# GpSimd's wide weight operations as four pieces each, in a decoder layer on eight cores

**Profile.** One profiled execution on the slowest core, in us unless ns is written; L12 is line 12 of the kernel. 1 busy time (PEld: TensorE's weight loads), 2 busy tenths in 40 slices (PEclk: granted clock), 3 DMA queues, 4 the chain that ended last, 5 costly groups with the idle time before them and its releaser, 6 DMA issues.

```text
span 136.2 us, 2167 instructions; the slowest of 8 cores (132.9 to 136.2 us)
## 1 busy us (share of the span) xinstructions
PE 108.0 (79%) x835; PEld 75.6 (55%) x835; DVE 102.9 (76%) x167; ACT 46.8 (34%) x125; POOL 50.3 (37%) x50
## 2 busy tenths in 40 slices
PE   5699894699999696039906979986998999999950
PEld 2197461478786263028605877875866555558530
DVE  5824899969869489988999975739397768899741
ACT  3010512430456014022522255775683222342300
POOL 7200069234190799957999000000002121222021
PEclk9999888758888888755875588888888888888887
DMA  4998999999998988000200634720200000000011
GB/s 124 239 235 232 237 373 318 304 177 257 241 248 174 215 252 292 8 0 33 106 0 0 166 110 93 256 95 23 114 0 5 0 0 0 0 0 2 0 34 34
DMA packets 7341, 17.02 MB, mean 125 GB/s; under 512 B 1072, under 2 KB 3728, under 8 KB 7332
## 3 DMA queue, kind: packets, MB, share of 16 engines
q1 hardware_dynamic: 7332, 16.89, 46.2%
HBM read 13.63 MB, written 0.24 MB: 102 GB/s over the span
## 4 chain that ended last, share of the span: by engine, by line
PE 39%; DVE 28%; DMA 19%; ACT 4%; SPq 3%; issue 3%; POOL 1%; POOLq 0%; DVEq 0%; ACTq 0%
PE ps L302 35%; DMA raw<-in_w_gate 8%; DMA floor_b<-floor_rows 5%; DVE mparts L1026 4%; DVE nmx L1022 4%; PE ps L305 4%; DMA qst<-qparts 4%; DVE nmx L1014 4%; DVE nmx L1005 3%; DVE hs L932 3%; ACT prob L782 2%; DMA floor_rows<-floorT 2%; DVE prob L1034 1%; DVE wsc L895 1%; DVE qparts L994 1%
## 5 line engine op out<-in xcount | busy, mean ns | idle before, releaser
L1005 DVE TENSOR_REDUCE nmx<-ps 112x2 f32<-112x750 f32 x16 | 14.5, 931 | 5.7 <-PE ps L302 5.6
L302 PE MATMUL ps<-warm 128*128 128x512 bf16 (+1 forms) x47 | 16.0, 465 | 1.8 <-DVE warm L942 1.4
L782 ACT ACTIVATE prob<-ps 125x448 f32<-125x448 f32 x24 | 12.9, 542 | 9.5 <-PE ps L302 9.3
L1034 DVE SCALAR_TENSOR_TENSOR prob<-prob,floor_b 125x1344 f32<-125x1344 f32 x8 | 12.3, 1552 | 3.8 <-DMA floor_b<-floor_rows 3.8
L1226 POOL TENSOR_SCALAR rstd<-mv 112x1 f32<-112x1 f32 x4 | 0.9, 225 | 35.1 <-DVE mv L926 35.1
L302 PE MATMUL ps<-kst,qst 96*112 96x375 bf16 x32 | 10.4, 423 | 1.6 <-DMA qst<-qparts 1.3
L302 PE MATMUL ps<-qst,kst 99*125 99x112 bf16 x96 | 10.8, 249 | 0.9 <-ACT prob L782 0.7
L302 PEld LDWEIGHTS ps<-qst,kst 99*125 99x125 bf16 x96 | 9.0, 161 | 2.3 <-ACT prob L782 1.7
L1241 POOL TENSOR_TENSOR raw<-wt,wsc 128x1408 f32<-128x1408 f32 x3 | 8.3, 2781 | 4.3 <-DVE wt L887 4.2
L305 PE MATMUL ps<-identb,mparts 112*24 112x112 bf16 x4 | 1.0, 249 | 11.2 <-DVE mparts L1026 11.2
L1248 POOL TENSOR_TENSOR wt<-raw,wsc 128x1408 f32<-128x1408 f32 x3 | 7.8, 2588 | 3.7 <-DVE wsc L903 3.6
(11 more groups left out here) (169 smaller groups left out, 252.9 us busy)
## 6 DMA issues: line engine op xcount, KB each, us to landing
scan<-in_scan SPq DMA_DIRECT2D x6, 484.0 KB, 10.9
kst<-kparts SPq DMA_DIRECT2D x12, 187.5 KB, 9.7
prob<-in_scan SPq DMA_DIRECT2D x4, 484.0 KB, 9.1
floor_b<-floor_rows SPq DMA_DIRECT2D x4, 437.5 KB
kparts<-in_scan SPq DMA_DIRECT2D x2, 484.0 KB, 10.0
raw<-in_w_gate SPq DMA_DIRECT2D x1, 704.0 KB, 11.4
raw<-in_w_up SPq DMA_DIRECT2D x1, 704.0 KB, 13.3
raw<-in_w_down SPq DMA_DIRECT2D x1, 704.0 KB, 14.4
```

What stands on the lines that cost most here:

```text
L302: return nc.tensor.matmul(o, l, r, start=start, stop=stop)
L782: nc.scalar.activation(prob[i][:, c, :], bank[4 + g % 2][0:KP, 0:G * N], ACT.Exp, scale=SCALE, accum_out=wsum[b][:, g:g + 1]).then_inc(exp ...
L1005: nc.vector.tensor_reduce(nmx[b][:, half, 1, first:first + 2], ps[0:N, at * 512:(at + 2) * 512].rearrange("p (j k) -> p j k", j=2)[:, :, 0 ...
L1034: nc.vector.scalar_tensor_tensor(out=prob[i][:], in0=prob[i][:], scalar=1.0, in1=fl, op0=ALU.min, op1=ALU.max).then_inc(clip_ok[i], 1)
```

**Starting point.**

| what | value |
|---|---|
| time, median of 3 runs | 139.72 us (139.69 to 143.16) |
| span of the profiled execution, slowest core | 136.2 us |
| TensorE busy | 108.0 us (79%) |
| VectorE busy | 102.9 us (76%) |
| GpSimd busy | 50.3 us (37%), 50 instructions |
| ScalarE busy | 46.8 us (34%) |
| chain that ended last | TensorE 39%, VectorE 28%, transfers 19% |
| of it VectorE L1026, L1022, L1014 | 4%, 4%, 4% |

**Reference program.**

```python
x = layernorm(x + attn(x, Wq, Wk, Wv, Wfc, bfc, gamma, beta))
x = layernorm(x + cross_attn(x, ctx, Wq, bq, Wk, bk, Wv, bv, Wo, bo))   # 16 heads, 375 keys
x = layernorm(x + ffn(x, w_gate, w_up, w_down))                         # 256 -> 704 -> 256

def fp4_quant_dequant(x):              # blocks of 16 along the last dim
    xb = x.reshape(shape[:-1] + (shape[-1] // 16, 16))
    scale = max(max(abs(xb)) / 6.0, 1e-12)
    xn = xb / scale
    idx = searchsorted(_MID, abs(xn))
    return _GRID[idx] * sign(xn) * scale
def ffn(x, w_gate, w_up, w_down):
    h = silu(fp4_linear(x, w_gate)) * fp4_linear(x, w_up)
    return fp4_linear(h, w_down)       # fp4_linear rounds both x and w
```

**Change tried.** Six operations in the source are split: each 128x1408 operation of GpSimd becomes four of 352 columns, and the last part of the keys two of 375. The semaphore is incremented by the last piece, as before by the whole; there is no wait between the pieces of one operation. In all there are 11 wide operations and two of the keys.

```diff
 def split_keys(b):
     pool.wait_ge(keys_mid, b + 1)
-    nc.gpsimd.tensor_tensor(kparts[b][:, 2], krest[b], kparts[b][:, 1], ALU.subtract).then_inc(keys_low, 1)
+    for m in range(DK):
+        last = nc.gpsimd.tensor_tensor(kparts[b][:, 2, m], krest[b][:, m], kparts[b][:, 1, m], ALU.subtract)
+    last.then_inc(keys_low, 1)
...
+def quarters():
+    return [(slice(q * WCOLS // 4, (q + 1) * WCOLS // 4), slice(q * WBLK // 4, (q + 1) * WBLK // 4)) for q in range(4)]
 def weight_grid(w):
...
-    nc.gpsimd.tensor_tensor(blocks(wt0[w % 2][:]), blocks(raw[w][:]), wide(wsc[w][:, WBLK:], 128), ALU.mult).then_inc(w_grid, 1)
+    for cols, blks in quarters():
+        last = nc.gpsimd.tensor_tensor(blocks(wt0[w % 2][:, cols]), blocks(raw[w][:, cols]), wide(wsc[w][:, WBLK:][:, blks], 128), ALU.mult)
+    last.then_inc(w_grid, 1)
 def weight_round(w):
...
-        nc.gpsimd.tensor_scalar(t1, t1, LEAST, None, ALU.max).then_inc(pool_limit, 1)
+        for cols, _ in quarters():
+            last = nc.gpsimd.tensor_scalar(t1[:, cols], t1[:, cols], LEAST, None, ALU.max)
+        last.then_inc(pool_limit, 1)
         pool.wait_ge(pool_limit, 1)
-    nc.gpsimd.tensor_tensor(t0, t1, t0, ALU.add).then_inc(pool_added, 1)
+    for cols, _ in quarters():
+        last = nc.gpsimd.tensor_tensor(t0[:, cols], t1[:, cols], t0[:, cols], ALU.add)
+    last.then_inc(pool_added, 1)
     pool.wait_ge(pool_added, w)
-    nc.gpsimd.tensor_tensor(t0, t1, t0, ALU.subtract).then_inc(pool_round, 1)
+    for cols, _ in quarters():
+        last = nc.gpsimd.tensor_tensor(t0[:, cols], t1[:, cols], t0[:, cols], ALU.subtract)
+    last.then_inc(pool_round, 1)
 def weight_out(w):
     pool.wait_ge(w_round, 1) if w == 0 else pool.wait_ge(pool_round, w)
-    rescale(128, raw[w][:], wt0[w % 2][:], wsc[w][:, 0:WBLK]).then_inc(w_quant, 1)
+    for cols, blks in quarters():
+        last = rescale(128, raw[w][:, cols], wt0[w % 2][:, cols], wsc[w][:, blks])
+    last.then_inc(w_quant, 1)
```

**Predicted.** The prediction took VectorE's small SBUF operations waiting for GpSimd, and TensorE waiting for them, as the bound. Added piece costs of 0.6, 2.1 and 1.3 us made 4.0, less perhaps 0.3 of slack: 143.4 us, range 139.8 to 145.0.

**Effect.** Change in run time: -7.0%.

The kernel takes 129.78 us (median of 4 runs, 128.98 to 130.69), against 139.7 us before: a ratio of 0.930, 95% interval 0.920 to 0.941. The forecast was 143.4 us, and slower. In some executions one die of this chip runs a few per cent slower; ratios leave those runs out, so in the experiments a ratio can differ from the quotient of two medians, and where no ratio is given the fastest runs are compared.

The account below looks back on a forecast made before the run.

Parts of the forecast that it names:

- these waits bound the stage: Between 51 and 73 us, six VectorE waits for GpSimd, 2.38 to 3.11 us each, lie on the chain that ended last.
- back-to-back work on GpSimd isn't interrupted: At seams between GpSimd pieces VectorE gets no turn; each four pieces hold it off like one long operation.
- The pieces' own cost: On GpSimd, each further piece adds 0.14 us: 0.43 per wide operation, 0.14 per key split, 4.0 us on the path.
- The way to the other side: VectorE does get in at the pieces' seams, giving about 130 us; faster by over 2% had chance 0.17.
- Its main term: If VectorE gets in at seams, the six waits of 16 us in all shrink to about 0.5 us each.
- Its term for hs: If VectorE gets in at seams, the normalization's hs operations end 2 us sooner.

**Why the prediction was wrong.**

The main cause of the result: VectorE's small operations wait for GpSimd only until its running instruction ends, and they do get in at the seam to the next (where one ends and the next begins), though the records of GpSimd's instructions overlap there by 0.04 us. Pieces of 352 columns cut the longest of these operations, 0.16 us of it work, from 3.11 to 0.96 us, and the 20 operations of 112x8 that stand between the score products and the turn of the maxima from 17.4 to 7.2 us in sum (medians of the cores). With pieces only in the stage of the scores, and everything earlier whole, the kernel took 129.66 us (ratio 0.920, interval 0.910 to 0.931), the whole gain; with pieces of twice the length everywhere the longest small operation took 1.70 us on the median core and the fastest run 132.56 us, between the 138.68 of the kernel before and the 127.49 with late pieces of 352 columns, measured together. A faster TensorE clock is not the cause: cores with a mean granted clock of 0.77 to 0.79 in both profiles went from 136.1 to 127.0 us.

- **That these waits bound the stage was right.** Before, the 112x8 operations L1014, L1022 and L1026 made up some 12% of the chain that ended last, and the six of them that waited ended within 0.05 us of a GpSimd operation. The Trainium skill, SBUF — State Buffer, section "Who interferes with whom", says that a VectorE instruction with two SBUF inputs contends with a GpSimd instruction that reads SBUF, and that the one that issues first has the shared ports for its whole instruction while the other fully blocks. The trace agrees: L1026, with both inputs in SBUF, took 2.55 us against a whole operation and 0.73 against a piece.
- **The step that failed: "back-to-back work on GpSimd isn't interrupted".** From it four pieces were taken to hold VectorE off like one long operation, which left only their cost, 3.7 us slower; the kernel became 9.9 us faster. The step came from one seam, where an operation of the normalization, hs (L932, 112x256), had stood for 4.14 us over two GpSimd operations. That reading was true, on all eight cores, but it did not hold for the 112x8 operations in the stage of the scores; why hs was passed over stays open. The trace of the kernel before had the other case too, later and on four cores. Timeline of core 2 of the kernel before:

```profile
37.79 2.59 POOL L1248 TENSOR_TENSOR wt<-raw,wsc 128x1408 f32<-128x1408 f32 x1 [3.60 <-DVE wsc L903]
39.09 1.54 DVE L994 CAST qparts<-hT 128x448 bf16<-128x448 f32 x1
40.34 1.41 POOL L1292 TENSOR_TENSOR vs<-x1s,rows 112x512 f32<-112x512 f32 x1
```

  L1292 starts 0.04 us before L1248 ends, with no gap, just as at the other seam. Yet the cast L994, waiting since 39.09, ended at 40.63, long before L1292 (41.75), and L1292 took 1.41 us where it takes 1.27 us on core 0: it had let the cast go first. In the kernel after, every 112x8 operation that had stood 0.1 us or longer at a seam got in there; four that had come only 0.05 or 0.06 us before a seam waited for the next.
- **The pieces' own cost was about right and didn't count.** 0.43 us for each wide operation was forecast, 4.0 us in all on the path; a multiplication went from 2.59 to 3.02 us, an addition from 3.15 to 3.63. GpSimd's last wide operation ended 2.5 us later (75.4 to 77.9 us), but VectorE no longer followed GpSimd, and TensorE takes the last of those weights only from 86 us on (the earliest core).
- **The way to the other side that was named, about 130 us, is what happened.** It had been given a chance of 0.17, too little for a claim that stood on one pair of instructions. Its main term held: the six operations that had waited 16 us in all took 2.0 on the slowest core (others wait a little now, L1015 0.98 us), and the span fell by 10.7 us. Its term for hs had the right size (2.5 us sooner, 2 forecast) but nothing of it reached the scores, so that the sum came out so close is in part luck.
- **The early part.** hs ended 2.5 us sooner and the last query transfer was issued 4.0 us sooner, but the scores began at 48.7 us against 48.1: TensorE waited 7.2 us for the query parts on the slowest core, and the transfer engines were busy throughout. With only the early operations in pieces the kernel took 136.5 us (ratio 0.980, interval 0.968 to 0.992), not the 139 to 140 that I expected, most likely because GpSimd's weight work then ran 3 us ahead and the waits, which end with it, ended sooner; no run shows that by itself. This gain and that of the late pieces don't add: late pieces alone bring 0.920, both 0.930.

**What to carry to other kernels.**

Where small VectorE operations on the critical path run beside long GpSimd operations on SBUF, cut the GpSimd operations: here 0.14 to 0.16 us for each further piece bought waits of hardly more than one piece, with no semaphore between the pieces. It isn't certain for every operation: the 112x256 one passed over seams. Look for records of a few columns that take microseconds and end with a GpSimd record. Before a rule is taken from one seam, collect every seam of all cores' traces: here one pair of operations said no on all eight cores and another, in the same trace, said yes on four.

**What was not expected of the hardware.**

- Whether hs gets in at a seam wasn't a matter of chance. hs (112x256, float32, scalars from SBUF) got in on eight cores of eight or on none. After a piece of 352 columns it got in when 352 columns followed (it took 947 ns) and not when 1056 followed (4276 ns). It got in after 1056 columns when 352 followed, having stood 1.92 us. It missed the seams 704 to 704, 704 to 375 and 375 to 375 one after the other, and three of four seams before key pieces of 188. The 112x8 operations got in at seams of 704 columns with 704 next. What sets hs apart was not found.
- The block works both ways. In the kernel after, four GpSimd pieces at 69.83 us took 6.30 us instead of 3.63: VectorE's L1034 (1.55 us) ran at the start of the first piece and again of the third, and these took 2.22 and 2.33 us where the other two took 0.92 and 0.95:

```profile
69.71 1.56 DVE L1034 SCALAR_TENSOR_TENSOR prob<-prob,floor_b 125x1344 f32<-125x1344 f32 x1 [1.71 <-DMA floor_b<-floor_rows]
...
69.83 6.30 POOL L1273 TENSOR_TENSOR wt<-wdT,wt 128x352 f32<-128x352 f32 x4
...
72.89 1.54 DVE L1034 SCALAR_TENSOR_TENSOR prob<-prob,floor_b 125x1344 f32<-125x1344 f32 x1
```

- The reductions L1005, which read PSUM, took 0.92 to 0.94 us beside GpSimd's pieces (931 ns on average before, 932 after) and never waited. Neither did the reduction L895, which reads 128x1408 from SBUF: it took 1.60 to 1.62 us, beside GpSimd's pieces and alone. The Trainium skill, SBUF — State Buffer, section "Who interferes with whom", says that `tensor_reduce` on trn2 never contends with GpSimd; the trace agrees.
